# Another order for the bulk DMA queue inside an attention head

### What does this kernel compute?

```python
def _L0_cond_ref(x, c, Wq, bq, Wk, bk, Wv, bv, Wo, bo, W1, b1, W2, b2, Wada, bada):
    ada = jax.nn.silu(c) @ Wada + bada
    shift_msa, scale_msa, gate_msa, shift_mlp, scale_mlp, gate_mlp = jnp.split(ada, 6, axis=-1)
    h = _ln(x) * (1.0 + scale_msa) + shift_msa
    q = (h @ Wq + bq).reshape(B, L, H, DH)
    k = (h @ Wk + bk).reshape(B, L, H, DH)
    v = (h @ Wv + bv).reshape(B, L, H, DH)
    scores = jnp.einsum('blhe,bshe->bhls', q, k)
    A = jax.nn.softmax(scale * scores, axis=-1)
    out = jnp.einsum('bhls,bshd->blhd', A, v)
    x = x + gate_msa * (out_as_rows @ Wo + bo)
    h2 = _ln(x) * (1.0 + scale_mlp) + shift_mlp
    m = gelu(h2 @ W1 + b1) @ W2 + b2
    return x + gate_mlp * m
```

### What does the change do?

Inside a head, the load of the partial sums of head g-1 moves ahead of the wait for the values of head g-1 and of the loads of trailing parts and v. The store of head g-1's output moves from ahead of the reciprocals to the end of the head, behind the shifts. The change covers heads 1 to 30; nothing else differs, and every transfer is still made.

```diff
@@ def head(g), in the sync block @@
                 sp.wait_ge(b_mm, g * FILLS)
                 if g + 2 < G:
                     load_hi(g + 2, (g + 2) % HI_BUF)
+                load_sums(g - 1)
                 sp.wait_ge(pv_mm, START + g * NT)
                 load_lo(g + 1, (g + 1) % TWO)
                 load_v(g + 1, (g + 1) % TWO)
-                store_head(g - 1, (g - 1) % TWO)
-                load_sums(g - 1)
                 store_rec(g - 1)
                 put_max(g + 1, (g + 1) % TWO)
+                store_head(g - 1, (g - 1) % TWO)
```

### What does the profiler show before the change?

One profiled execution on the slowest core, in us unless ns is written; L12 is line 12 of the kernel. 1 busy time (PEld: TensorE's weight loads), 2 busy tenths in 40 slices (PEclk: granted clock), 3 DMA queues, 4 the chain that ended last, 5 costly groups with the idle time before them and its releaser, 6 DMA issues.

```text
span 2810.4 us, 49503 instructions
## 1 busy us (share of the span) xinstructions
PE 2469.3 (88%) x19544; PEld 1368.3 (49%) x19544; DVE 1749.0 (62%) x2878; ACT 1426.2 (51%) x2622; POOL 1503.1 (53%) x706
## 2 busy tenths in 40 slices
PE   7998667988888898898998999879998887999998
PEld 5787532333333343343343434334443344888887
DVE  5443546766667676677776777667776624566653
ACT  3332124666566666566665666656666653222121
POOL 0000124677667677676776767767677754332320
PEclk9999877999899999899998999989999888999999
DMA  8655331222111222111221112211122112212300
GB/s 266 205 181 172 113 105 44 62 65 58 51 48 48 58 66 65 49 48 55 67 63 53 49 57 68 61 53 48 57 68 64 46 40 81 61 60 74 105 30 31
DMA packets 204948, 210.33 MB, mean 75 GB/s; under 512 B 112384, under 2 KB 145152, under 8 KB 195328
## 3 DMA queue, kind: packets, MB, share of 16 engines
q1 hardware_dynamic: 202224, 205.56, 24.1%
q10 hardware_dynamic: 2512, 1.86, 0.2%
HBM read 146.30 MB, written 60.82 MB: 74 GB/s over the span
## 4 chain that ended last, share of the span: by engine, by line
PE 55%; SPq 32%; DMA 6%; DVE 3%; ACT 2%; issue 1%; POOL 0%; ACTq 0%; POOLq 0%; DVEq 0%
SPq L506 22%; PE ps L1216 17%; PE ps L1347 10%; SPq L489 7%; PE ps L1456 6%; PE ps L1338 5%; PE ps L1313 5%; PE ps L1325 5%; PE ps L1327 3%; DMA sums_c<-partial_sums 2%; PE ps L1329 2%; DMA q_lo<-work 1%; PE ps L1334 1%; DVE part_max L1042 1%; PE ps L1225 1%
## 5 line engine op out<-in xcount | busy, mean ns | idle before, releaser
L686 POOL TENSOR_TENSOR work<-work 128x1024 f32<-128x1024 f32 x576 | 1352.3, 2385 | 676.2 <-ACT work L835 429.7
L1042 DVE TENSOR_REDUCE part_max<-ps 128x1 f32<-128x512 f32 x1984 | 1234.8, 683 | 348.0 <-PE ps L1313 347.3
L835 ACT ACTIVATE work<-ps 128x512 f32<-128x512 f32 x2048 | 1061.4, 603 | 559.2 <-PE ps L1334 512.3
L1347 PE MATMUL ps<-work 128*32 128x512 f32 x4096 | 581.6, 642 | 0.2 <-ACT work L835 0.2
L1313 PE MATMUL ps<-acts_r 32*128 32x512 f32 x1344 | 425.5, 489 | 168.0 <-DVE part_max L1042 162.2
L1216 PE MATMUL ps<-acts_r,weights_r 128*128 128x512 f32 x1536 | 381.0, 398 | 4.9 <-DVE acts_r L962 3.8
L1325 PE MATMUL ps<-acts_r 32*128 32x512 f32 x1408 | 305.9, 481 | 29.1 <-DVE work L975 20.6
L1216 PEld LDWEIGHTS ps<-acts_r,weights_r 128*128 128x128 f32 x1536 | 291.8, 192 | 69.7 <-issue 6.8
L1313 PEld LDWEIGHTS ps<-acts_r 32*128 32x128 f32 x1344 | 184.8, 190 | 280.6 <-DVE part_max L1042 250.2
L1325 PEld LDWEIGHTS ps<-acts_r 32*128 32x128 f32 x1408 | 147.7, 190 | 354.5 <-DVE part_max L1042 158.9
L1327 PE MATMUL ps<-acts_r 32*128 32x512 f32 x1408 | 263.9, 405 | 0.0
(11 more groups left out here) (88 smaller groups left out, 2432.5 us busy)
## 6 DMA issues: line engine op xcount, KB each, us to landing
acts_r<-k_hi SPq DMA_DIRECT2D x32, 1024.0 KB
acts_r<-k_lo SPq DMA_DIRECT2D x32, 1024.0 KB
work<-in_x SPq DMA_DIRECT2D x16, 1024.0 KB, 5.5
q_hi<-work SPq DMA_DIRECT2D x32, 256.0 KB, 2.6
q_lo<-work SPq DMA_DIRECT2D x32, 256.0 KB, 3.3
k_hi<-work SPq DMA_DIRECT2D x32, 256.0 KB, 2.6
k_lo<-work SPq DMA_DIRECT2D x32, 256.0 KB, 3.2
v_rows<-work SPq DMA_DIRECT2D x32, 256.0 KB, 2.0
```

Of the source, the lines that this page charges most:

```text
L686: nc.gpsimd.tensor_tensor(psum_acc[:, at], first, prob[:, t % RING, at], ALU.add).then_inc(add_ok, 1)
L835: nc.scalar.activation(prob[:, t % RING, j * CH:(j + 1) * CH], ps[:, bank, :], ACT.Exp, scale=SCALE).then_inc(exp_ok, 1)
L1042: nc.vector.tensor_reduce(part_max[:, r * TT + q // NQ, q % NQ:q % NQ + 1], ps[:, bank, :], AX.X, ALU.max).then_inc(a_max, 1)
L1347: mm = nc.tensor.matmul(ps[j * DH:(j + 1) * DH, O_BANK, :], v_sb[g % TWO][:, t, :], prob[:, t % RING, j * CH:(j + 1) * CH], start=(t == 0) ...
```

### How fast was the old version?

| | before |
|---|---|
| median of 3 runs | 2795.83 us (2795.09 to 2797.91) |
| profiled execution | 2812.2 us, span 2810.4 us |
| mean granted TensorE clock | 0.927 of full speed |
| TensorE busy | 2469.3 us (88%) |
| VectorE busy | 1749.0 us (62%) |
| ScalarE busy | 1426.2 us (51%) |
| GpSimd busy | 1503.1 us (53%) |
| value matmuls (L1347) | 4096, 642 ns each, in 32 heads |
| sums of exponentials (L1338 alone) | 1792 matmuls, 657 ns each |
| maxima on VectorE (L1042) | 1984 reductions, 683 ns each |
| sums of tiles on GpSimd (L686) | 576 additions, 2385 ns each |
| chain that ended last, by engine | PE 55%, SPq 32%, DMA 6%, DVE 3% |
| the chain's longest part | SPq L506, 22% of the span |

### Faster or slower?

The edit saved 8.9% of the run time.

The kernel after the change took 2548.91 us (median of 3 runs, 2544.04 to 2552.45) against 2795.83 us before. The ratio is 0.9114, with a 95% interval of 0.9088 to 0.9139: 246.9 us less, or 8.2 us for each of the 30 heads that the change covers. The prediction was 2565 us.

A forecast was written before the change was run, and what follows sets the result against it. Stage 2 was taken as bound by TensorE, with one hole per head; about 60 us a head against 50 us of work plus 1 to 2 us of holes, written as 225 to 240 us saved, gave 2565 us, range 2530 to 2630.

The forecast's parts named there:

- The hole: In each head, VectorE waits 5.8 us for the partial sums and TensorE stops 5.9 us; both expected to go.
- The clock: Around TensorE's stop the granted clock was 0.50 (1.2 GHz), against 1.00 where TensorE was fully busy.
- the milder miss: Only TensorE's 5.9 us wait per head, or part of it, comes back as gain: about 2620 us; no chance of its own.
- When the sums land: Partial sums issued about 8 us into the head, expected some 17 us in, 13 us before VectorE needs them.
- The holes that would stay: TensorE holes of 1 to 2 us per head, allowed because VectorE and GpSimd are busy 44 and 43 of 51 us.
- The sum: Per head, about 60 us before, 50 us of TensorE work, 1 to 2 us of holes; 7.5 to 8 us gained.
- the period before: Length of a head before the change, taken as about 60 us from ten waits in 600 us.
- The strongest way to the other side: Trailing k and v land too late for the next head, TensorE waits as long as before: 2810 us; slower given 0.03.
- The store: Output store moved behind the shifts, where the queue is drained; should cost SyncE about 2 us.

### Why was the prediction right?

**The main cause.** VectorE waited in each head for the partial sums of the head before, which the queue delivered after the trailing k, v and the head outputs. The wait was 6.6 us per head (205.5 us in 31 heads), TensorE stood idle 7.2 us per head and worked at the lower clock behind the hole. Loading the sums ahead of this bulk took the wait away, and 246.9 us with it. Three runs show it, beside a kernel before of 2803.4 us. With the load of the sums moved alone the kernel took 2544.7 us. With the old order of the queue, and VectorE reading the sums after step 12 instead of step 8, it took 2542.9 us, so the order matters only through this wait. With the new order and the sums read after step 3, before they land, a wait of 5.4 us per head came back and the kernel took 2733.7 us.

**The hole, right, its length a little short.** The prediction took a VectorE wait of 5.8 us and a TensorE stop of 5.9 us per head from ten heads, and expected both to go. Over all heads VectorE's wait was 6.6 us and TensorE's idle time 7.2 us; the forecast didn't rest on the shorter figures, since it was made from whole periods. In the profile after, VectorE waits for the sums once in the whole kernel, in the tail, for 5.5 us, and TensorE is busy 49.73 of the 49.84 us of a head.

**The clock, right.** It took the granted clock of 0.50 (the 1.2 GHz level) as a follower of the hole, and counted it into the gain by taking the pace of the full-speed stretch for the whole head. Busy time per head fell from 52.0 to 49.8 us with the clock at 1.00 throughout, so 2.2 us per head, about a quarter of the gain, is clock. When the hole was put back by reading the sums too early, busy time went back to 51.7 us. So the milder miss that it named, in which only the 5.9 us of the stop come back and the time is about 2620 us, didn't come: the part of the clock came back too. The Trainium skill, page "TensorE: Matmul & The Clock Gate", section "What's actually happening", says that the default state is throttled and that activity releases the throttle; the traces agree: 0.50 behind the hole of the kernel before, 1.00 across heads without one.

**When the sums land, wrong by several microseconds.** The prediction had the sums asked for 8 us and landed 17 us into a head. They were asked for at 16.4 us and landed 3.8 us later, at 20.2 us. The step that failed is the time at which the last store of partial sums has landed, for which SyncE has to wait. This store is issued on ScalarE's queue 10.0 us into the head, and SyncE's wait for it ended at 1360.66, so it took 6.4 us to land:

```profile
1354.24 0.48 ACTq L815 DMA_DIRECT2D partial_sums<-work  x1
```

```profile
SPq L513 <- DMA partial_sums<-work: 15.1, 1, 15.1
```

The trace of the kernel before has the same store 10.1 us into its head, at 1451.70. The margin to VectorE's need at 30 us was 10 us instead of 13, and the outcome didn't change. The loads of trailing parts started 16.8 us into the head, 11 us later than before where a few microseconds were expected, and this too was forgiven.

**The holes that would stay, mis-sized.** The prediction allowed 1 to 2 us per head for them, because VectorE and GpSimd would then be busy for 44 and 43 of 51 us. They were busy for 40.6 and 42.2 us of a head, and did not hold TensorE up: its idle time left is 0.3 us.

**The sum, close in part by luck.** Its own terms, a period of 60 us less 50 us of work and 1 to 2 us of holes, give 8 to 9 us per head, 240 to 270 us in 30 heads. It wrote 7.5 to 8 us, 225 to 240 us, and none of its terms explains this slip. In the profiles the period fell from 59.1 to 50.1 us, so by 9.0 us. Two errors made the forecast gain too small: the holes, taken 0.7 to 1.7 us per head too large (21 to 51 us in 30 heads), and the slip (15 to 30 us). Two made it too large: the period before, taken 0.9 us too long (26 us), and the trace that the terms were read from. Its execution took 2812.2 us, 16.4 us above the timed median, so the two profiles are 259.7 us apart (252.3 of them in 28 whole heads) and the timed medians 246.9 us. The errors partly cancelled, and the forecast of 2565 us was 16 us too high.

**The strongest way to the other side, not seen.** Trailing k and v behind the sums were to come too late for the next head. With the change they were handed over by 19.5 us into a head of 50 us, and no wait of TensorE for them stands in the profile after.

**The store, right that it is cheap, but it added nothing once the sums were moved.** Behind the shifts the output store took 1.9 us of SyncE's time, as forecast (2 us). With only the store moved the kernel took 2738.3 us against 2803.4 us before, a quarter of the gain: the load of the sums then stood 15.6 us in the same place, and VectorE still waited 4.6 us per head. With only the sums moved the store held SyncE for 18.8 us, and the full gain was there (2544.7 us).

### What carries over to other kernels?

When an engine that takes its work in order waits for a small transfer, look at what is ahead of that transfer on its queue: the chain gave 22% of the span to an output store whose result nobody waited for, and the small load behind it was what mattered. There are two cures, worth the same here: issue the small load ahead of the bulk, or read its result later in program order (one constant changed: 2542.9 us, against 2544.7 us with the sums moved, side by side). When TensorE stands still in every period, price the hole as its idle time plus the slower work behind it, by the pace of a stretch at full clock.

### What did the runs show of the hardware?

- What stood behind the loads of trailing k and of v held SyncE, large or small: 19.98 us for the four stores of 64 KB, 15.63 us for the one load of 56 KB in the same place. In a drained queue the same four stores took 1.90 us.
- Idle time of 4.9 us per head came with 1.9 to 2.0 us more of busy time at the lower clock, and idle time of 7.2 us with 2.2 us more, so over these two lengths the part of the clock hardly grew with the hole.
- An 8 KB store of ScalarE's queue lands late while SyncE's queue loads. Issued 10 to 11 us into a head, beside the loads of leading q and k (1.25 MB), it landed 6.0 us after its issue (median of 29 heads after the change, 5.3 to 7.7, by the semaphore events of the trace); the same kind of store issued 43 to 44 us into the head, with no such load under way, landed after 1.9 us (median of 29, 1.6 to 2.2). No run took the loads away at the first place. The Trainium skill, page "DMA: Bandwidth & Descriptors", section "Issuing engines are not separate DMA queues", says that transfers issued by different engines run on the same DMA engines and interleave.
